# Expert rows of a mixture layer brought to their tokens expert by expert, instead of by one product over all rows at the end

### What is the reference?

```python
# E = 8 experts, C = 512 rows each, N = 2048 tokens (the first 16 of the 32 sequences)
x = hidden_states.reshape(-1, d)                 # d = 256
tok = top_idx.T                                  # (8, 512), drawn at random, repeats possible
gathered = x[tok]
h = gelu(einsum('ecd,edf->ecf', gathered, W1) + b1[:, None, :])      # f = 1024
out_e = einsum('ecf,efd->ecd', h, W2) + b2[:, None, :]
w = combine_weights[tok, e_ids]
weighted = (out_e * w[..., None]).reshape(-1, d)
out = zeros_like(x).at[tok.reshape(-1)].add(weighted)
# the layer's result is h + out; rows of one token, in one expert or in several, are summed
```

### Which lines change?

Each expert's rows reach their tokens in the loop, one expert later. The result rows live in DRAM, in the kernel's output: in the rotary stage SyncE stores `x` of the first 16 sequences there. For each expert:

- GpSimd gathers the 512 rows that this expert will change from the output into `e_acc` (four indirect DMAs), after all four write-backs of the expert before have landed.
- VectorE builds an equality matrix `e_eq` of the expert's 512 row indices with themselves (four instructions, 128x512), from `idx_row`, the indices laid along the free axis; TensorE and ScalarE make `idx_row` for all experts during expert 0 (32 small matmuls, eight copies of 128x512).
- VectorE scales and adds the bias for two chunks at once, ScalarE makes the high half, VectorE the low half (`e_out`).
- TensorE multiplies `e_eq` by `e_out` (32 matmuls of 256 columns, 16 behind the first product's step 3 and 16 behind step 5 of the next expert), so that rows of one token all hold their common sum.
- VectorE multiplies by the combine weight and adds to `e_acc`; GpSimd writes the four chunks back indirectly, each after the one before has landed, and then gathers for the next expert. The token rows of later experts are gathered up to four experts ahead.

The product over all rows at the end, `hot`, `wout` and the stores behind it are gone.

```diff
--- before.py
+++ after.py
@@ -167,15 +167,20 @@
     e_w1s = [w1s[:, :, :, :], qs[:, 0, :, :].rearrange("p a n -> p (a n)").rearrange("p (h k n) -> p h k n", h=2, k=KD)]
     e_w2s = [w2s[:, :, :, :], qs[:, 1, :, :].rearrange("p a n -> p (a n)").rearrange("p (h k n) -> p h k n", h=2, k=KF)]
     e_raw2 = pr[:, :, :, :].rearrange("p u h t -> p (u h t)").rearrange("p (k n) -> p k n", k=KF)
-    wout = ks[:, :, :, :, :].rearrange("p a b e n -> p (a b e n)").rearrange("p (c h n) -> p c h n", c=NCH, h=2)
+    spare = ks[:, :, :, :, :].rearrange("p a b e n -> p (a b e n)")
+    e_out = spare[:, 0:4096].rearrange("p (a c h n) -> p a c h n", a=2, c=CAP // P, h=2)
+    e_eq = spare[:, 4096:8192].rearrange("p (a c n) -> p a c n", a=2, c=CAP // P)
+    e_acc = spare[:, 8192:12288].bitcast(F32).rearrange("p (a c n) -> p a c n", a=2, c=CAP // P)
+    idx_row = spare[:, 12288:16384].rearrange("p (e n) -> p e n", e=E)
     e_raw2_0 = hid[:, 0, :, :].bitcast(F32).rearrange("p k n -> p (k n)").rearrange("p (k n) -> p k n", k=KF)
     e_x = [c_x, a_x]
     e_row = [row1, row2]
     e_b1c = sb("e_b1c", [P, E, KF], F32)
     e_idx = sb("e_idx", [P, E, CAP // P], I32)
     e_idxf = sb("e_idxf", [P, NCH], F32)
+    e_idx16 = sb("e_idx16", [P, NCH], F16)
+    ident_h = sb("ident_h", [P, P], F16)
     e_cw = sb("e_cw", [P, NCH, E], F32)
-    num16 = a_xt[:, :, :, :].rearrange("p k a n -> p (k a n)").rearrange("p (i n) -> p i n", n=HOT)
     e_tmp = cx
 
 
...
@@ -186,6 +191,7 @@
     ps_c = [psum(f"ps_c{i}", [P, 512]) for i in range(2)]
     rows_ps = [ps_s[i][:, :, :].rearrange("p h t -> p (h t)") for i in range(2)]
     out_ps = [ps_st[i][:, :, :].rearrange("p h t -> p (h t)") for i in range(2)]
+    comb_ps = [ps_o, ps_a]
     o_ps = ps_o[:, 0:8 * HV].rearrange("p (h v) -> p h v", v=HV)
 
 
...
@@ -332,18 +338,13 @@
 
     def experts(eng, expert):
 
+        expert(0, 0, 0, 0, True, False)
         with eng.Fori(0, E // 2 - 1) as k:
-            expert(k * 2, 0, k, False)
-            expert(k * 2 + 1, 1, k, False)
-        expert(E - 2, 0, E // 2 - 1, False)
-        expert(E - 1, 1, E // 2 - 1, True)
-
-    def hot(i, ch):
-
-        if i % 2:
-            return qs[:, :, :, :].rearrange("p a b n -> p (a b n)").rearrange("p (c n) -> p c n", c=NCH)[:, ch, :]
-        w = (w1s, w2s)[ch // (NCH // 2)]
-        return w[:, :, :, :].rearrange("p a k n -> p (a k n)").rearrange("p (c n) -> p c n", c=NCH // 2)[:, ch % (NCH // 2), :]
+            expert(k * 2 + 1, 1, k, k + 1, False, False)
+            expert(k * 2 + 2, 0, k + 1, k + 1, False, False)
+        expert(E - 1, 1, E // 2 - 1, E // 2, False, True)
+
+    SUM_AT = (3, 5)
 
     block = ctx.enter_context(nc.Block())
 
...
@@ -407,6 +408,7 @@
                     sp.wait_ge(c_xn, (n - 2) * GB + GB)
                     sp.nop(nofuse=True)
                     sp.dma_start(tokens_d.rearrange("(b t) d -> t b d", t=T)[:, bass.ds(gc * GB, GB), :], c_x[:]).then_inc(m_out, 16)
+                    sp.dma_start(out.rearrange("b t d -> t b d")[:, bass.ds(gc * GB, GB), :], group(gc)).then_inc(m_base, 16)
             if prep == "c":
 
                 sp.wait_ge(s_w1, la + 1)
...
@@ -458,7 +460,7 @@
         for g in range(MB // GB, NG):
             sp.dma_start(out[g * GB:(g + 1) * GB].rearrange("b t d -> t b d"), group(g)).then_inc(s_out, 16)
 
-        def expert(e, par, k):
+        def expert(e, par):
             one = bass.ds(e, 1)
 
             sp.wait_ge(m_l1, e)
...
@@ -468,18 +470,18 @@
             sp.nop(nofuse=True)
             sp.dma_start(e_raw2, e_w2[one, :, :].rearrange("l (k p) n -> p (l k) n", p=P)).then_inc(m_ld2, 16)
 
-            sp.wait_ge(m_w, e * 4 - 4)
+            sp.wait_ge(c_free, fe(e - 2) + 4)
             sp.nop(nofuse=True)
             sp.dma_start(e_row[par][:], e_b2[one, :].broadcast_to([P, D])).then_inc(m_row[par], 16)
 
         with sp.Fori(1, E // 2) as k:
-            expert(k * 2, 0, k)
-            expert(k * 2 + 1, 1, k)
-        for g in range(MB // GB):
-            sp.wait_ge(m_fin, (g + 1) * GB)
-            sp.nop(nofuse=True)
-            sp.dma_start(out[g * GB:(g + 1) * GB].rearrange("b t d -> t b d"), group(g)).then_inc(s_out, 16)
-        sp.wait_ge(s_out, NG * 16)
+            expert(k * 2, 0)
+            expert(k * 2 + 1, 1)
+        sp.wait_ge(s_out, (NG - MB // GB) * 16)
+        sp.nop(nofuse=True)
+        sp.wait_ge(m_base, MB // GB * 16)
+        sp.nop(nofuse=True)
+        sp.wait_ge(m_put, E * (CAP // P) * 16)
         sp.nop(nofuse=True)
 
 
...
@@ -571,10 +573,38 @@
 
         walk(pool, step)
 
-        for e in range(2, E):
+        rows = out[0:MB].rearrange("b t d -> (b t) d")
+
+        def sums_before(e):
+            for ch in range(CAP // P):
+                pool.indirect_dma_start(e_acc[:, e % 2, ch, :], None, rows,
+                                        bass.IndirectOffsetOnAxis(ap=e_idx[:, e, ch:ch + 1].bitcast(U32), axis=0)
+                                        ).then_inc(m_acc, 16)
+
+        def sums_after(e, ch):
+            pool.wait_ge(m_sum, e * (CAP // P) + ch + 1)
+            wait(pool, m_put, (e * (CAP // P) + ch) * 16)
+            pool.indirect_dma_start(rows, bass.IndirectOffsetOnAxis(ap=e_idx[:, e, ch:ch + 1].bitcast(U32), axis=0),
+                                        e_acc[:, e % 2, ch, :], None).then_inc(m_put, 16)
+
+        def next_rows(e):
             pool.wait_ge(c_ready, max(ue(e - 2) - 2, U_E + 2))
             for ch in range(CAP // P):
                 expert_rows(e, ch)
+
+        next_rows(2)
+        pool.wait_ge(m_base, MB // GB * 16)
+        pool.wait_ge(pv, INST * UNITS)
+        sums_before(0)
+        next_rows(3)
+        for e in range(E):
+            for ch in range(CAP // P):
+                sums_after(e, ch)
+            if e + 1 < E:
+                pool.wait_ge(m_put, (e + 1) * (CAP // P) * 16)
+                sums_before(e + 1)
+            if e + 4 < E:
+                next_rows(e + 4)
 
 
     @block.scalar
...
@@ -665,7 +695,12 @@
             token_hi(U_E + j + 1, j)
         act.wait_ge(m_l2, 1)
 
-        def expert(e, par, k_, last):
+        def out_hi(e, par, last):
+            for j in range(2):
+                act.wait_ge(c_free, fe(e) + j + (1 if last else 3))
+                nc.scalar.activation(e_out[:, par, 2 * j:2 * j + 2, 0, :], e_tmp[:, 2 * j:2 * j + 2, :], ACT.Copy).then_inc(m_wh, 1)
+
+        def expert(e, par, k_, kn, first, last):
             for j in range(KF):
                 act.wait_ge(c_ready, ue(e) + j + 1)
                 act.wait_ge(m_lo, e * KF + max(j - 1, 0))
...
@@ -673,10 +708,14 @@
                                      scale=1.0 / WS, bias=e_b1c[:, bass.ds(e, 1), j:j + 1].rearrange("p a b -> p (a b)")).then_inc(m_g, 1)
                 act.wait_ge(m_g, e * KF + j + 1)
                 nc.scalar.activation(hid[:, 0, j, :], act32[:, j % 2, :], ACT.Copy).then_inc(c_hi, 1)
+                if first:
+                    act.wait_ge(m_rowp, j + 1)
+                    nc.scalar.activation(idx_row[:, j, :], comb_ps[j % 2][:, :], ACT.Copy).then_inc(m_rowi, 1)
             if not last:
                 for j in range(KD):
                     token_hi(ue(e) + KF + j + 1, j)
                 split_hi(e + 1, 1 - par)
+            out_hi(e, par, last)
 
         experts(act, expert)
 
...
@@ -892,15 +931,41 @@
         pe.wait_ge(c_free, U_E + 2)
         pe.wait_ge(p_exp, INST * UNITS)
 
-        def expert(e, par, k_, last):
+        def index_row(e):
+
+            wait(pe, m_rowi, e - 1)
+            for ch in range(CAP // P):
+                c = e * (CAP // P) + ch
+                last = mm(comb_ps[e % 2][:, T * ch:T * ch + T], e_idx16[:, c:c + 1].broadcast_to([P, P]), ident_h[:], start=True, stop=True)
+            last.then_inc(m_rowp, 1)
+
+        def sum_equal(e, par, half):
+
+            if half == 0:
+                pe.wait_ge(m_eq, e + 1)
+                pe.wait_ge(m_w, e * 2 + 2)
+            for i in range(2):
+                for ch in range(CAP // P):
+                    for hl in range(2):
+                        last = mm(comb_ps[half][:, D * i:D * i + D], e_eq[:, par, ch, T * (2 * half + i):T * (2 * half + i) + T],
+                                  e_out[:, par, ch, hl, :], start=ch + hl == 0, stop=ch + hl == CAP // P)
+            last.then_inc(m_comb, 1)
+
+        def expert(e, par, k_, kn, first, last):
             for j in range(KF):
                 if j == 0:
                     pe.wait_ge(c_free, fe(e) - 2)
                     pe.wait_ge(m_l1, e + 1)
                 pe.wait_ge(m_g, e * KF + max(j - 1, 0))
                 feed_1(ps_c[j % 2], e_w1s[par], j).then_inc(c_ready, 1)
+                if first:
+                    if j == 0:
+                        pe.wait_ge(m_idxf, 2)
+                    index_row(j)
+                elif j in SUM_AT:
+                    sum_equal(e - 1, 1 - par, SUM_AT.index(j))
             if not last:
```

(109 more changed lines are left out.)

### What did one profiled run look like?

How to read it: one execution, slowest core, us unless ns; L and a number is a source line. 1 busy time by engine, 2 the same in 40 slices (tenths; PEclk the granted TensorE clock), 3 DMA queues, 4 the chain that set the end, 5 groups by cost and what they waited for, 6 DMA issues and landing times.

```text
span 2758.6 us, 68104 instructions
## 1 busy us (share of the span) xinstructions
PE 2344.5 (85%) x22960; PEld 1737.2 (63%) x22960; DVE 1973.7 (72%) x3969; ACT 1663.3 (60%) x4088; POOL 1211.8 (44%) x1469
## 2 busy tenths in 40 slices
PE   3798989888898998889899988889886666579999
PEld 1566667666666776666667666666555444456688
DVE  3777777777777777777777777777776667557763
ACT  0666766656666665667666566667555556576610
POOL 4454444435444444544454444444443445752000
PEclk8899999999999999999999999999999888889999
DMA  6322332233233222322332232233123223433300
GB/s 149 92 52 61 72 57 48 47 73 73 48 73 64 51 47 64 82 48 61 65 63 47 62 56 48 55 70 63 36 46 67 55 54 76 73 122 123 107 9 24
DMA packets 171533, 178.04 MB, mean 65 GB/s; under 512 B 37137, under 2 KB 145553, under 8 KB 171153
## 3 DMA queue, kind: packets, MB, share of 16 engines
q1 hardware_dynamic: 167056, 164.77, 27.7%
q0 software_dynamic: 4096, 8.53, 1.1%
HBM read 125.01 MB, written 48.23 MB: 63 GB/s over the span
## 4 chain that ended last, share of the span: by engine, by line
PE 57%; DVE 19%; issue 13%; ACT 4%; POOL 3%; DMA 3%; DVEq 1%; SPq 1%; ACTq 0%; POOLq 0%
PE ps_c L840 14%; PE ps_c L849 12%; PE ps_c L929 4%; PE ps_a L765 4%; DVE negm L1032 3%; PE ps_a L746 3%; PE ps_st L849 3%; DVE a_x L954 3%; PE ps_s L703 2%; PE ps_s L706 2%; PE ps_st L718 2%; PE ps_st L717 2%; PE ps_c L787 2%; DVE x L1154 2%; ACT shift L597 1%
## 5 line engine op out<-in xcount | busy, mean ns | idle before, releaser
L529 POOL TENSOR_TENSOR pr_lo<-pr 128x512 f16<-128x512 f32 x640 | 693.5, 1084 | 1102.5 <-ACT pr L626 1030.3
L597 ACT ACTIVATE shift<-mask_ts,negm 128x128 bf16<-128x128 bf16 x2560 | 812.1, 390 | 239.5 <-DVE negm L1032 238.9
L1032 DVE TENSOR_REDUCE negm<-ps_s 128x4 f32<-128x512 f32 x640 | 437.1, 683 | 264.7 <-PE ps_s L706 264.2
L626 ACT ACTIVATE pr<-ps_st 128x512 f32<-128x512 f32 x640 | 371.3, 580 | 107.1 <-PE ps_st L718 107.0
L717 PE MATMUL ps_st<-ident,shift 128*128 128x128 bf16 x2560 | 370.3, 225 | 76.4 <-ACT shift L597 76.4
L840 PE MATMUL ps_c<-c_xt,w1s 128*128 128x512 f16 x1728 | 403.1, 385 | 9.5 <-DVE act L1122 4.8
L718 PE MATMUL ps_st<-qs,ks 128*128 128x128 f16 x2560 | 370.0, 225 | 4.1 <-issue 4.0
L849 PE MATMUL ps_c<-w2s,hid 128*128 128x256 f16 x3072 | 356.3, 273 | 0.7 <-issue 0.3
L717 PEld LDWEIGHTS ps_st<-ident,shift 128*128 128x128 bf16 x2560 | 256.4, 101 | 124.6 <-ACT shift L597 89.3
L849 PEld LDWEIGHTS ps_c<-w2s,hid 128*128 128x128 f16 x3072 | 290.4, 98 | 34.8 <-DVE hid L1126 0.5
L703 PE MATMUL ps_s<-mask_ts,ident 128*128 128x512 bf16 x640 | 254.8, 398 | 66.1 <-DMA ks<-stack_d 49.8
(11 more groups left out here) (127 smaller groups left out, 3857.6 us busy)
## 6 DMA issues: line engine op xcount, KB each, us to landing
stack_d<-qk_hl SPq DMA_DIRECT2D x80, 512.0 KB, 2.8
qs<-stack_d SPq DMA_DIRECT2D x160, 256.0 KB, 4.9
ks<-stack_d SPq DMA_DIRECT2D x320, 128.0 KB, 4.8
raw_f<-in_L_tok_w_dram SPq DMA_DIRECT2D x8, 1024.0 KB, 6.0
raw_f<-in_L_ffn_W_dram SPq DMA_DIRECT2D x8, 1024.0 KB, 5.3
pr<-in_L_ffn_W_dram SPq DMA_DIRECT2D x7, 1024.0 KB, 6.2
out_dram<-x SPq DMA_DIRECT2D x8, 512.0 KB, 3.1
tokens_d<-c_x SPq DMA_DIRECT2D x4, 512.0 KB, 6.1
```

The lines of the kernel that those rows point to most:

```text
L529: nc.gpsimd.tensor_tensor(pr_lo[:, s % 4].rearrange("p h t -> p (h t)"), flat, hi_view(flat), ALU.subtract).then_inc(p_lo, 1)
L597: last = nc.scalar.activation(shift[:, u % 2, h, :], mask_ts[:, :], ACT.Identity, bias=negm[:, u % 4, h:h + 1])
L626: nc.scalar.activation(pr[:, s % 4], ps_st[s % 2][:], ACT.Exp, scale=SCORE).then_inc(p_exp, 1)
L1032: V.tensor_reduce(negm[:, u % 4, :], ps_s[u % 2][:], AX_X, ALU.max, negate=True).then_inc(mx, 1)
```

### How long did it take before?

| | before |
|---|---|
| median of 3 runs | 2760.86 us (2756.91 to 2761.88) |
| the profiled execution | 2760.45 us, its span 2758.6 us |
| TensorE busy over the span | 2344.5 us (85%) |
| VectorE busy | 1973.7 us (72%) |
| ScalarE busy | 1663.3 us (60%) |
| GpSimd busy | 1211.8 us (44%) |
| mean granted TensorE clock, 0 to 2200 us | 0.97 |
| the same, 2500 to 2740 us | 1.00 |

### What was predicted before the run?

TensorE was taken to bound the kernel. Removing 115.5 us behind the loop and adding in-loop products, expert 0's copies and a 20 us tail gave a 2693 us span; the time, 2 us above, was 2698 us, range 2677 to 2735.

### Did it help?

The kernel now needs 1.8% less time.

The changed kernel took 2708.85 us (median of 4 runs, 2706.74 to 2710.22), the kernel before 2758.89 us beside it (4 runs, 2756.23 to 2761.88). The ratio is 0.9821, with a 95% interval of 0.9808 to 0.9833: 50 us, or 1.8%, faster. The profiled execution has a span of 2706.3 us.

What follows compares the result with a forecast made beforehand.

Steps and rivals of the forecast that it cites:

- end of the loop to end of the span, before: Behind the loop's last product at 2643.1 us: 115.5 us of the 2758.6 us span, all of which the change removes.
- early store of the base rows and small collisions: Storing the base rows early, plus small collisions, was said to add a few us.
- products inside the loop, seven experts: On TensorE, 32 added matmuls of 0.109 us for each expert, 3.5 us; seven experts inside the loop, 24.5 us.
- indices laid out in expert 0: In expert 0 ScalarE makes eight more copies of 0.63 us, which puts it above TensorE there: about 5 us.
- end of the loop to end of the span, after: Behind the loop: scaling and halves 2.2 us, matmuls 3.5, add 0.5, four write-backs in series 14; tail 20 us.
- The chain through DRAM: In the loop, four write-backs (14 us) and four gathers (some 7 us) must fit in a 25 us period.
- The price of a plain write-back: GpSimd's indirect store of 128 KB, which no row shows, estimated at 3.5 us; four take 14 us.
- The prediction's other branch: At 30 us the DRAM chain would set the loop's period and cost 35 us more.
- VectorE's equality instructions: Four in the loop, twice as wide as those of 281 ns: about 2.2 us an expert, fitting beside TensorE's period.

### Why was the prediction right, and where its terms were off?

The prediction was 2698 us with a range of 2677 to 2735 us and a chance of 0.95 for faster. Measured were 2708.85 us against 2758.89 us, ratio 0.9821 (0.9808 to 0.9833). Direction and range held; the point was 11 us low: it stood for a gain of 2.3% on the 2760.86 us known then, and 1.8% came. At a margin of 2% that counts as "same", which the prediction had given a chance of 0.01, so its 0.95 for faster was too sure.

**The main cause of the 50 us is matmuls left out on the engine that bounds the kernel.** Before, the product of all 4096 expert rows with all 2048 tokens was 1024 matmuls of 0.109 us, 111.8 us in one piece, with TensorE at a granted clock of 1.00 (the share of full speed that it was given); with the last add and store 115.5 us lay behind the experts' loop. Now each expert's rows meet only the same expert's 512 row indices, 256 matmuls in all. Their place in the loop gave nothing: with every one of these products made twice, the kernel took 2723.02 us, and its loop of experts was 24.5 us longer than in a run with single products in which TensorE had no waits for VectorE either (225.9 and 201.4 us); 7 x 32 x 0.109 us is 24.4 us. The gain is one of count, not of overlap.

In the spans of the two profiles (2758.6 and 2706.3 us) the sum reads as follows; the prediction's 2698 us are 2 us above its span.

| term | predicted us | measured us |
|---|---|---|
| end of the loop to end of the span, before | -115.5 | -115.5 |
| early store of the base rows and small collisions; measured: start of the loop | +3 | +1.7 |
| products inside the loop, seven experts | +24.5 | +24.4 |
| indices laid out in expert 0 | +5 | +1.7 |
| short waits in experts 2 and 4 that are gone | 0 | -2.2 |
| TensorE's waits in experts 3 to 6, and slower matmuls around them | 0 | +10.6 |
| end of the loop to end of the span, after | +20 | +26.9 |
| sum | -63 | -52.4 |

**The chain through DRAM was named as the risk, sized at 21 us, and said to fit barely in a period of 25 us. It took 28.0 us.** The chain is what GpSimd does for an expert: four write-backs of summed rows, each after the one before has landed, then four gathers of the rows that the next expert changes. TensorE's own work for an expert is 25.2 us, so at 28.0 us a round GpSimd falls behind, until VectorE waits for gathered rows and TensorE for VectorE.

The price of a plain write-back was right: 3.2 us from one to the next, against an estimate of 3.5 us. Two things were missing. The first is GpSimd's own order: the prediction counted write-backs (14 us; measured 17.8 us) and gathers of sums (7 us; measured 5.3 us), and not the four token gathers behind them (5.0 us), whose data is needed much later. Yet the next expert's first write-back stands behind them on the same engine. With the token gathers moved into the time in which write-backs land, and nothing else changed, the kernel took 2698.28 us and TensorE had no wait for VectorE left in the loop. The second is one write-back in each of the experts 0 to 4 that took 6.6 to 7.5 us to land, with two weight loads of 1 MB beside it; the others took 2.4 to 3.1 us, and one of expert 6 took 3.8 us with neither a load nor a weight split beside it, which the traces don't explain. With the weight loads of 1 MB cut to 32 KB the longest took 3.9 us and the kernel 2699.06 us. Either step brings the round under TensorE's 25.2 us, and either alone gives back the 10.6 us: the loop took 201.4 us in both runs instead of 211.9 us.

The prediction's other branch, a chain of 30 us that costs 35 us, was too dear as well: at 28.0 us it cost 10.6 us and not seven times 2.8 us. By the trace, the slack of the first experts is used up first, and behind the write-backs of experts 4 to 6 stand no token gathers. Of the 10.6 us, 6.8 us are waits; 1.7 us are matmuls of expert 6 at a granted clock of 0.58 right behind TensorE's waits, a cost that the prediction did not have.

Of the 4 to 5 us by which that slow write-back is late, 0.9 to 1.5 us are GpSimd's instruction itself, 1.9 to 2.5 us long instead of 1.0 us while VectorE splits weights; that part stayed when the loads were cut. The Trainium skill, "SBUF — State Buffer", section "Who interferes with whom", states that a VectorE instruction with two inputs in SBUF contends with a GpSimd instruction that reads SBUF, and calls the port pair that they share an exclusive lock. It infers, though, that making a DMA's descriptors needs only the write side of that pair, and by this such a VectorE instruction would not hold up a DMA of GpSimd. For this pair the measurement says that it does: in the run with the weight loads cut to 32 KB one split ended at 2569.20 us and the write-back's instruction, begun 0.7 us after the split, at 2570.05 us.

**The tail was 26.9 us, not 20 us.** Its parts: 2.3 us for bias, high and low half (2.2 predicted); 1.75 us of matmuls in front of the first sum (3.5 predicted, but the second half hides behind the wait that follows); 3.3 us waiting for the gathered sums, which the four write-backs of the expert before held up (not predicted); 0.8 us for add and issue (0.5); 12.0 us for four write-backs in series (14); and 6.7 us from the last landing to the end of the program (not predicted). Those last 6.7 us are GpSimd's drain at the end of the program. The kernel before had one too, but its last DMA instruction had ended 184 us before the span did. With the last expert's write-backs left out the kernel took 2695.07 us, and GpSimd's drain again ended last, 3.9 us after VectorE. In the sum of the tail two terms that were 3.8 us too long hide a part of the 10 us that were not predicted.

In this last series, with nothing beside it, a write-back lands in 2.4 us. The Trainium skill, "DMA: Bandwidth & Descriptors", section "Anatomy of one DMA — SWDGE (gpsimd) path", gives 2.0 us and the bytes over 436 GB/s for a DMA of GpSimd, which for 128 KB makes an estimate of 2.3 us; the measured 2.4 us agree.

**Expert 0 cost 1.7 us, not 5.** ScalarE does make eight more copies, of 0.58 us, and does set the pace there: 1.73 us a step where the first product takes 1.3 us. Expert 0 now takes 25.5 us, 3.8 us more than most others took before (21.7 us). But it took 23.8 us in the kernel before already, 1.7 us of it because its first matmuls were slow:

```profile
2465.75 4.45 PE L840 MATMUL ps_c<-c_xt,w1s 128*128 128x512 f16 x12 [2.03 <-DVE c_xt L1173]
...
2511.27 2.75 PE L840 MATMUL ps_c<-c_xt,w1s 128*128 128x512 f16 x12
```

The granted clock was 0.68 and 0.63 in the stretches 2465 to 2468 and 2468 to 2470 us of that profile; in the changed kernel's it was 1.00 from 2466 us on. So the copies cost up to 3.8 us, and the small 1.7 us is partly luck. VectorE's equality instructions took 1.4 us an expert instead of 2.2 us, off the critical path in either case.

**Open:** the loop began 1.7 us later than before, and 1.4 to 4.7 us later in the profiles of the four experiments. The early store of the base rows (four DMAs of 512 KB in the rotary stage) is the candidate; it was not taken out alone, and one profile of before does not show how much this start varies.

### What carries over to other kernels?

When the bounding engine multiplies by a matrix that is mostly zeros, count the matmuls that a narrower match would need, before looking for overlap. When a loop gets a chain through DRAM, write down the whole round of the engine that issues it, with every instruction in its queue and with the landing time measured beside the other traffic; an instruction whose result is needed much later still delays what stands behind it, and it belongs where that engine waits for a landing. Let GpSimd's last DMA of a program come early, or count its drain in the tail.

### What did the runs show of the hardware that was not expected?

- GpSimd's drain at the end of the program ended 7.6 to 8.5 us after its last indirect DMA instruction in the kernel before, the changed one and the one without the last write-backs, whether that was a gather or a store. In the changed kernel that is 6.5 us after the last data had landed, and 6.7 us of the time.
- An indirect write-back of 128 KB took 2.4 us to land alone (once 3.8 us) and 6.6 to 7.5 us with two loads of 1 MB beside it, of which 0.9 to 1.5 us are GpSimd's instruction held up beside VectorE's weight split.
- A comparison of f16 with one scalar per partition took 281 ns for 256 columns and 357 ns for 512.
- The same 75 matmuls, behind a wait of 1.15 us, took 8.36 us in experts 4 and 5 and 10.03 us in expert 6, where the granted clock was 0.58 in the first 3.7 us. The wait just before that one was 1.0 us in experts 4 and 5 and 1.3 us in expert 6.
